# TensorE's loop in a scan over 64 chunks: two chunks a turn, closing after the attention products, with the seam before it merged

**Profile.** The page is one execution under the profiler, slowest core; times in us unless marked ns, Lnnn a source line. Parts: engine busy times, 40 slices in busy tenths (PEclk is TensorE's granted clock), DMA queues, the critical chain, the costliest instruction groups (busy, mean ns, idle before and its releaser), DMA issues.

```text
span 576.0 us, 30352 instructions
## 1 busy us (share of the span) xinstructions
PE 489.2 (85%) x12556; PEld 319.1 (55%) x12556; DVE 428.6 (74%) x1526; ACT 347.4 (60%) x1166; POOL 327.4 (57%) x590
## 2 busy tenths in 40 slices
PE   0699899998578988898888888888896699998996
PEld 0344344444466776777777666667675344455663
DVE  4756888898566588898888888888865667676552
ACT  3344444323366588888888899988765487553321
POOL 1276999989244366666665655566753677330112
PEclk9999999999677599999999999999978899998998
DMA  8300111112011111111111000101100500000223
GB/s 338 126 24 15 37 38 36 38 41 56 15 28 26 25 30 28 38 28 33 32 28 27 2 1 1 37 19 38 37 19 4 172 1 2 1 2 1 74 75 146
DMA packets 15136, 24.74 MB, mean 43 GB/s; under 512 B 4228, under 2 KB 4968, under 8 KB 15080
## 3 DMA queue, kind: packets, MB, share of 16 engines
q1 hardware_dynamic: 15080, 24.10, 13.7%
HBM read 11.50 MB, written 4.19 MB: 27 GB/s over the span
## 4 chain that ended last, share of the span: by engine, by line
PE 30%; DVE 25%; ACT 10%; issue 8%; POOL 1%; POOLq 0%; ACTq 0%
PE PS L1168 6%; PE PS L925 4%; PE PS L1256 3%; PE PS L907 3%; PE PS L361 3%; ACT work L1557 3%; DVE work L1342 2%; DVE work L1337 2%; DVE work L1323 2%; DVE work L1301 2%; PE PS L1153 2%; PE PS L1195 2%; DVE work L1320 2%; DVE PS L1339 2%; PE PS L1180 2%
## 5 line engine op out<-in xcount | busy, mean ns | idle before, releaser
L1168 PE MATMUL PS<-work 32*32 32x32 f32 x4064 | 61.1, 197 | 37.0 <-DVE work L1342 23.4
L1168 PEld LDWEIGHTS PS<-work 32*32 32x32 f32 x4064 | 55.6, 111 | 42.7 <-issue 42.2
L1412 POOL TENSOR_TENSOR work<-work,mask 128x256 f32<-128x256 f32 x64 | 46.7, 730 | 44.2 <-ACT work L1532 44.2
L1301 DVE TENSOR_REDUCE work<-work 128x4 f32<-128x128 f32 x64 | 18.3, 286 | 57.8 <-ACT work L1557 57.8
L512 PE MATMUL PS<-X,work 128*128 128x512 f32 x128 | 60.5, 618 | 0.3 <-ACT X L435 0.3
L1424 POOL TENSOR_TENSOR work<-work,lrh 128x4 f32<-128x4 f32 x64 | 12.9, 202 | 75.7 <-DVE work L1315 70.2
L1153 PEld LDWEIGHTS PS<-work 64*32 64x32 f32 x2048 | 35.0, 115 | 26.7 <-issue 25.5
L1153 PE MATMUL PS<-work 64*32 64x64 f32 x2048 | 46.2, 233 | 3.2 <-issue 2.3
L664 POOL TENSOR_TENSOR work<-work 128x512 f32<-128x512 f32 x32 | 43.9, 1372 | 8.1 <-DVE work L582 8.1
L1195 PE MATMUL PS<-cst 128*128 128x256 f32 x126 | 47.7, 462 | 0.0
L1180 PE MATMUL PS<-work 32*64 32x32 f32 x2016 | 44.7, 227 | 0.3 <-issue 0.3
(11 more groups left out here) (162 smaller groups left out, 1331.7 us busy)
## 6 DMA issues: line engine op xcount, KB each, us to landing
X<-in_x SPq DMA_DIRECT2D x4, 1024.0 KB, 8.0
TK<-KP SPq DMA_DIRECT2D x64, 64.0 KB, 1.9
X<-QP SPq DMA_DIRECT2D x64, 64.0 KB, 2.0
TK<-in_x SPq DMA_DIRECT2D x16, 256.0 KB, 2.8
out<-TK SPq DMA_DIRECT2D x16, 256.0 KB, 2.4
work<-in_rope SPq DMA_DIRECT2D x2, 512.0 KB, 9.2
cst<-in_consts SPq DMA_DIRECT2D x1, 289.0 KB, 4.9
work<-in_wk SPq DMA_DIRECT2D x1, 256.0 KB, 11.2
```

Source lines behind the costliest of these rows:

```text
L1168: mm = nc.tensor.matmul(PS[HD * a:HD * a + HD, bank, b * width:b * width + HD], AM[p][HD * a:HD * a + HD, b, part, :, :].rearrange("p e t ...
L1412: nc.gpsimd.tensor_tensor(AM[p].rearrange("p b s e t -> p (b s) e t"), S1[p].unsqueeze(2).broadcast_to([P, 2 * B, E, CS]), mask2.rearrange ...
```

**Old kernel.**

| what | value |
|---|---|
| median of 3 runs | 572.27 us (571.07 to 575.37) |
| the profiled execution's own time | 577.86 us |
| its span in the profile | 576.0 us |
| busy: TensorE, VectorE, ScalarE, GpSimd | 85%, 74%, 60%, 57% |
| mean granted clock | 0.943 |
| last update of chunk 0 to that of chunk 63 (VectorE, L1342) | 160.3 to 447.3 us |
| starts of the corrections in two neighbouring chunks (L1168) | 301.38 and 305.44 us |
| starts of the corrections four chunks apart | 176.03 and 201.28 us |

**Computes.**

```python
xn = ln(tokens(gn(x)))
XQ, XK, XV = rope(heads(xn @ q_w.T)), rope(heads(xn @ k_w.T)), heads(xn @ v_w.T)
eta = token_idx * sigmoid(xn @ lr_w + lr_b) / HD
def step(carry, inp):                       # 64 steps, one after the other
    W1c, b1c = carry
    xq, xk, xv, et = inp
    Z1 = xk @ W1c + b1c
    grad = ln_l2_bwd(Z1, xv - xk, g, bb)
    Attn1 = tril(xq @ xk.T)
    b1_bar = b1c - tril(et) @ grad
    Z1_bar = xq @ W1c - et * Attn1 @ grad + b1_bar
    W1n = W1c - (last_eta * xk).T @ grad
    b1n = b1c - (last_eta * grad).sum(-2, keepdims=True)
    return (W1n, b1n), xq + ln(Z1_bar, g, bb)
_, out = scan(step, (W1, b1), chunks)
x = x + ln(out, post_w, post_b) @ o_w.T
n = gn(x)
gs = descriptor(n, 5); gs = gs / sqrt(sum(gs * gs) + 1e-6)
return x + relu(W @ concat([n, gs]) + bias)
```

**Patch.** TensorE's run becomes: the bases of chunks 0 and 1, the query base of chunk 0, two fillers, the first corrections, updates and attention products; then a loop of 31 turns with two chunks each, in which a chunk begins with the next base and ends with the attention products and a filler; and behind the loop the last query base. The filler has 256 columns in the first chunk of a turn and 128 in the second, and waits for the current chunk's sum of squares instead of an earlier chunk's output rows. The state's first matmuls move into the first block, which gets three fillers and ScalarE's square-root table load at its end. The last block's target and transposes leave the first block and are done by VectorE in six pieces after chunks 1 to 6. ScalarE copies the first state ahead of the keys. VectorE transposes a finished output chunk straight into its place, and ScalarE's copies of it (`out_store`) and their buffer go.

```diff
                 permute(0, True)
                 with sp.Fori(1, NBLK) as i:
                     permute(i, False)
-                sp.wait_ge(s_kperm, NBLK * 128)
                 sp.wait_ge(s_sp2, 16)
             @block.tensor
             def _(pe):
+                def state_init():
+                    for k in range(J):
+                        nc.tensor.matmul(PS[:, WB + k, 0:B * HD].rearrange("p (b d) -> p b d", b=B), ident,
+                                         w0[:, k * HD:(k + 1) * HD].unsqueeze(1).broadcast_to([P, B, HD]),
+                                         start=True, stop=True, skip_group_check=True)
+                    nc.tensor.matmul(PS[:, BB, 0:B * HD].rearrange("p (b d) -> p b d", b=B), ident,
+                                     b0.unsqueeze(1).broadcast_to([P, B, HD]), start=True, stop=True,
+                                     skip_group_check=True).then_inc(s_state, 1)
+
                 def proj(i, m, first):
                     if m < 2 * J:
                         lhs = lambda j: wkv[:, j, m * P:(m + 1) * P]
...
                     for e in range(E):
                         for a in range(4):
                             mm = nc.tensor.matmul(
-                                PS[HD * a:HD * a + HD, 0, n * 8 * B:(n + 1) * 8 * B],
+                                PS[HD * a:HD * a + HD, 7, n * 8 * B:(n + 1) * 8 * B],
                                 ccol("spread", (n * E + e) * HD, HD),
                                 lrt.rearrange("p (k h) -> p k h", h=NH)[:, :, 4 * e + a],
                                 start=(e == 0), stop=(e == E - 1))
                 mm.then_inc(s_spread, 1)
+                state_init()
+
+                pe.wait_ge(s_ksw, NBLK * 2 * J)
+                for _ in range(3):
+                    nc.tensor.matmul(PS[:, 5, 256:512], ident, ccol("spread", 0, 256), start=True, stop=True,
+                                     skip_group_check=True)
             @block.vector
             def _(dve):
...
                 turn_rows(NBLK - 2)
                 dve.wait_ge(s_spread, 1)
                 nc.vector.tensor_copy(lrh.rearrange("p (s n) b -> p n s b", n=8),
-                                      PS[:, 0, 0:8 * 8 * B].rearrange("p (n s b) -> p n s b", n=8, b=B)
+                                      PS[:, 7, 0:8 * 8 * B].rearrange("p (n s b) -> p n s b", n=8, b=B)
                                       ).then_inc(s_lrh, 1)
-                finish_target(NBLK - 1)
-                turn_rows(NBLK - 1)
             @block.gpsimd
             def _(pool):
...
                         lrt.rearrange("p (s b h) -> p b s h", s=8, b=B)[:, 2 * k:2 * k + 2, :, :],
                         PS[:, 1 + k, :].rearrange("p (b s h) -> p b s h", b=2, s=8)[:, :, :, 0:NH], ACT.Sigmoid
                     ).then_inc(s_sig, 1)
+                nc.scalar.activation(sqrt_warm, eps5, ACT.Sqrt)
...
             @block.tensor
             def _(pe):
-                for k in range(J):
-                    nc.tensor.matmul(PS[:, WB + k, 0:B * HD].rearrange("p (b d) -> p b d", b=B), ident,
-                                     w0[:, k * HD:(k + 1) * HD].unsqueeze(1).broadcast_to([P, B, HD]),
-                                     start=True, stop=True, skip_group_check=True)
-                nc.tensor.matmul(PS[:, BB, 0:B * HD].rearrange("p (b d) -> p b d", b=B), ident,
-                                 b0.unsqueeze(1).broadcast_to([P, B, HD]), start=True, stop=True,
-                                 skip_group_check=True).then_inc(q["init"], 1)
-
                 def base(n, p, ready, state):
                     pe.wait_ge(q["init"], 1)
                     pe.wait_ge(q["kt2"], ready)
                     pe.wait_ge(q["qr"], ready)
-                    pe.wait_ge(q["kr"], min(n + 1, NC - 1) if isinstance(n, int) else ready)
-                    pe.wait_ge(q["wcopy"], state)
+                    pe.wait_ge(q["kr"], ready)
+                    pe.wait_ge(q["wcopy" if past(n, 1) else "w0"], state)
                     for b in range(B):
                         for k in range(J):
                             for a2 in range(2):
...
                                               start=False, stop=True, skip_group_check=True)
                     mm.then_inc(q["upd"], 1)
-                def filler(p):
-
-                    nc.tensor.matmul(PS[:, QB[p], 256:512], ident, ccol("spread", 0, 256), start=True, stop=True,
+                def filler(p, n=256):
+
+                    nc.tensor.matmul(PS[:, QB[p], 256:256 + n], ident, ccol("spread", 0, n), start=True, stop=True,
                                      skip_group_check=True)
-                def body(c, p):
+                def front(p, done, now, n):
                     o = 1 - p
-                    done, now, nxt = value(pe, c), value(pe, c + 1), value(pe, c + 2)
-                    before = value(pe, c - 1) if past(c, 2) else None
-                    if past(c, 1):
-                        pe.wait_ge(q["init"], 1)
-                        pe.wait_ge(q["gl"], done)
-                        pe.wait_ge(q["am"], done)
-                        pe.wait_ge(q["s1"], now)
-                        grads(ZW, ZB[p], o, 1).then_inc(q["corr"], 1)
-                        pe.wait_ge(q["init"], 1)
-                        pe.wait_ge(q["khx"], done)
-                        pe.wait_ge(q["bcopy"], done)
-                        update(o)
-                        grads(HD, QB[o], o, 0).then_inc(q["attn"], 1)
-                        if past(c, 2):
-                            pe.wait_ge(q["zq"], before)
-                        filler(p)
-                    else:
-                        base(0, 0, 1, 1)
-                    if not is_last(c):
-                        base(c + 1, o, nxt, now)
-                    else:
-                        pe_mean(pe, 0, True)
+                    pe.wait_ge(q["init"], 1)
+                    pe.wait_ge(q["gl"], done)
+                    pe.wait_ge(q["am"], done)
+                    pe.wait_ge(q["s1"], now)
+                    grads(ZW, ZB[p], o, 1).then_inc(q["corr"], 1)
+                    pe.wait_ge(q["init"], 1)
+                    pe.wait_ge(q["khx"], done)
+                    pe.wait_ge(q["bcopy"], done)
+                    update(o)
+                    grads(HD, QB[o], o, 0).then_inc(q["attn"], 1)
+
+                    pe.wait_ge(q["ss"], now)
+                    filler(p, n)
+
+                def query_base(p, now):
                     pe.wait_ge(q["init"], 1)
                     pe.wait_ge(q["qt2"], now)
                     pe.wait_ge(q["wcopy"], now)
-                    if past(c, 2):
-                        pe.wait_ge(q["zq"], before)
                     for b in range(B):
                         for k in range(J):
                             for a2 in range(2):
...
                                 mm = nc.tensor.matmul(
                                     PS[HD * a:HD * a + HD, QB[p], b * HD:b * HD + HD],
                                     QT2[p][r:r + 64, k * B + b, :, :].rearrange("p e t -> p (e t)"),
-                                    R[o][r:r + 64, k, b, 0:HD], start=(b == 0), stop=False,
+                                    R[1 - p][r:r + 64, k, b, 0:HD], start=(b == 0), stop=False,
                                     skip_group_check=True)
                     mm.then_inc(q["qbase"], 1)
-                run_chunks(pe, body)
+                base(0, 0, 1, 1)
+                base(1, 1, 2, 1)
+                query_base(0, 1)
+                for _ in range(2):
+                    filler(1)
+                front(1, 1, 2, 256)
+
+                with nc.Fori(0, NC // 2 - 1, engines=(mybir.EngineType.PE,), hint_back_edge=True) as two:
+                    for k in range(2):
+                        c, p = two * 2 + (1 + k), 1 - k
+                        now, nxt = (value(pe, c + n) for n in (1, 2))
+                        base(c + 1, 1 - p, nxt, now)
+                        query_base(p, now)
+                        front(1 - p, now, nxt, 128 * (2 - k))
+                query_base(1, NC)
+                pe_mean(pe, 0, True)
                 pe.wait_ge(q["gl"], NC)
                 pe.wait_ge(q["am"], NC)
                 grads(HD, QB[1], 1, 0).then_inc(q["attn"], 1)
...
                 def out_turn(c):
                     dve.wait_ge(q["zn"], c + 1)
-                    nc.vector.transpose(ZT.rearrange("p b d -> p (b d)"), ZN.rearrange("p b d -> p (b d)")
-                                        ).then_inc(q["zt"], 1)
+                    nc.vector.transpose(
+                        TT.rearrange("p e (b n) -> p b e n", b=B)[:, :, :, c * CS:(c + 1) * CS],
+                        ZN.rearrange("p b (e t) -> p b e t", e=E)).then_inc(q["ot"], 1)
                 def body(c, p):
                     zb = PS[:, ZB[p], 0:B * ZW].rearrange("p (b n) -> p b n", b=B)[:, :, 0:HD]
...
                     if past(c, 1):
                         out_rows(c - 1, 1 - p)
```

(57 more changed lines are left out.)

**Effect.** Faster: a run takes 2.9% less time than it did.

The changed kernel took 560.33 us, median of 4 runs (553.40 to 565.92), against 573.79 us for the kernel before (4 runs). The ratio of the two is 0.9707, with a 95% interval of 0.9659 to 0.9755: 2.9% faster. Two of the changed kernel's four runs, more than 1.5% above its fastest, are left out of the ratio, which is why it is lower than 560.33 / 573.79 = 0.977 and rests on two runs. The profiled execution took 558.46 us, with a span of 556.6 us and a mean granted clock of 0.957 (before: 577.86, 576.0 and 0.943).

A forecast was written before the change was run, and what follows sets the result against it. The prediction took a ring of TensorE's corrections, ScalarE's square and VectorE's steps to set each chunk's length in the scan. Gains of 3 + 2.5 + 5 + 4.5 = 15 us gave 557 us, range 548 to 567.

The forecast's parts named there:

- the sum of 15 us: Whole kernel: gains of 3, 2.5, 5 and 4.5 us added up, giving 557 us.
- a ring of waits: Inside the scan: TensorE's corrections, ScalarE's square, VectorE's steps and back were said to set the length of a chunk.
- the turn: Where TensorE's loop jumps back: 15 x 0.40 = 6 us saved off the critical path, net gain booked as 3 us.
- The exit: Where TensorE's loop is left: 3.40 us of standing within the corrections, moved behind the last update, 2.5 us gained.
- the delay of the next base: Behind the moved jump back: the next base comes an estimated 0.1 to 0.5 us later.
- the slack of the attention scores: In the scan: scores were copied about 0.2 us before they were needed.
- the halved filler: At the moved jump back, after the attention products: half the filler there was to take 0.35 us less.
- The first pass and the clock: First pass of the long unrolled loop: a shorter loop avoids half clock at 184 to 188; 9 us at even odds, 4.5 us.
- The seam between the two program blocks: Between the blocks: target, transposes and table load move, first base no longer queues; 3.7 + 1.3 + 1.5 less 1.5, 5 us.
- the six pieces of VectorE work: Early chunks of the scan: the moved target and transposes were to cost about 1.5 us.
- a clock that sinks under the thinner filler: Scan, slow side: two more low-clock stretches of 9 us, part of a 586 us case given little weight.
- ScalarE's copies of the finished output chunks: In the scan: the copies that ScalarE loses were called off the critical path, with no gain booked.

**Why the prediction was right, and which of its terms were not.**

**The total.** I forecast 557 us and faster by over 1%, with a range of 548 to 567. The median of the runs was 560.33 us, and the ratio gives 0.9707 x 573.79 = 557.0 us. Direction, size and range held, but the sum of 15 us was put together from terms that were off both ways. That it fits to within a few us is partly luck.

**The main cause of the gain is TensorE's loop.** With its old form alone put back into the changed kernel, the time rose from 0.9707 to 0.9936 of the kernel before, 13 (give or take 4) of the 16.8 us that the change is worth by the ratio; the medians of all runs differ by 10.7 us. The length of a chunk is set by a ring of waits, from TensorE's corrections over ScalarE and VectorE back to the next corrections, and the loop acts on it in two ways, each of which was seen by itself. One is the place of the turn, the point where the loop jumps back: between the query base and the corrections a turn costs 0.35 us of the chunk (0.40 in the kernel before), 4.1 us for the turns of the four-chunk loop after its first pass and at most 8.8 us for all turns of a two-chunk loop; behind the attention products it costs 0 to 0.02 us. The other is the length of the loop: one of four chunks lost 4.0 to 5.4 us in chunks 5 to 8, wherever it turned back, and one of two chunks at most 0.4. The exit at the old place adds 3.1 to 3.2 us.

**The turn, forecast as 6 us saved and 3 us given back.** This step was mis-sized twice. The 6 us were 15 turns of 0.40 us. The old loop turned back 14 times, and two of these turns lay in chunks of 4.6 us, where the corrections wait 0.88 us for ScalarE in any case; that leaves 12 x 0.40 = 4.8 us, and 4.1 us were measured for 11 of them with the old loop put back. And nothing was given back. I put the delay of the next base at 0.1 to 0.5 us, and the slack of the attention scores, which come out of it, at 0.2. The delay is 0.16 us, and stays within the slack: the corrections' idle time shrank from 0.36 to 0.21 us, and still ended with VectorE. The term was 4 to 5 us, not 3. I also credited the halved filler with easing the turn by 0.35 us. That was the wrong size, as a filler of 128 columns lasts 0.49 us and one of 256 lasts 0.70, so the half is 0.21; and it did not ease anything: with the full filler the base starts just as soon (0.78 us after the filler's start), because the turn's own gap is the longer of the two, and chunks take 4.06 us.

**The exit, forecast as 2.5 us.** Put back ahead of the corrections, with the old loop or with one of two chunks, it made one chunk 3.1 to 3.2 us longer (TensorE stands 2.8 to 2.95 us), and in the old loop the next ran at half clock for 2 us more. At the new place the last chunks take 4.06 us. I expected part of it to come back in the output of the last chunks, and that can't be read off: what follows the scan took 128.7 us before and 131.1 after, and between 129.5 and 133.7 in the other kernels built on the changed one, in no order of their loops. It was longer than before in all of them, so the profiles hand back 1 to 5 us there; no run shows why.

**The first pass and the clock, forecast as 9 us at even odds, 4.5 us.** The mechanism was right and came true in full in the profiles: chunks 5 to 8 took 25.25 us before and 16.71 after, 8.5 less, 0.4 of it a turn. With the old loop back it was 5.4 us. The order is gap first, clock after. In the kernel before TensorE stood 0.69 and 1.14 us, and the clock (the number behind the count of instructions in the windows of 4 us) fell after that:

```profile
175.52 0.33 PE L1232 MATMUL PS<-work 64*32 64x32 f32 x15 [0.69 <-issue]
...
179.75 1.04 PE L1153 MATMUL PS<-work 64*32 64x64 f32 x28 [1.14 <-issue]
```

```profile
176.00:180.00 4.00, 2.82 (x123) 0.98 0.16 37
180.00:184.00 4.00, 3.72 (x124) 0.50 0.17 39
```

With the old loop put back it stood 1.81 us in the window of 172 to 176 us, where the clock was 1.00, and the clock was 0.62 in the next.

**The seam between the two program blocks, forecast as 5 us net (3.7 + 1.3 + 1.5 - 1.5).** In the profile the first gradient comes 7.4 us earlier than before. Of that 1.55 us were there before the seam; the engines meet 2.7 us earlier for its own part, where I had 3.7; from the meeting to the first base it is 1.55 us less, and from there to the gradient 1.55 us less again. The three fillers that I added end 0.7 us after VectorE's last work there and may have held the meeting up by that; no run leaves them out by themselves. With the old seam put back the first gradient comes 5.5 to 7.4 us later, and the six pieces of VectorE work that moved into the scan (the last block's target and its transposes) cost far less than the 1.5 us that I took off: the four that ran at full clock made chunk 4 last 4.14 us and chunks 5 to 7 4.21 to 4.22 instead of 4.06, 0.5 us in all. The runs put the whole seam at 0.4 points, 2.5 us, with overlapping intervals; the trace and the runs together leave 2 to 7 us.

**What the sum left out.** A second stretch at half clock near the end of the scan was there before and after, and it was longer after: chunks 57 to 63 took 35.8 us, where 29.4 is to be had. That hid some 6 us of gain in the profiled execution, and may be part of the spread from 553 to 566 us. I had named a clock that sinks under the thinner filler as a way to the slow side and gave it little weight, because TensorE had kept the full clock where it was busy 78%. That risk may have come true in part, and the runs leave it open. In the changed kernel the clock sank behind 1.18 us of waiting for GpSimd, whose two additions for the output stage (L1470, from 388.81 us, 2.50 us long) come between its pieces of the scan there:

```profile
391.76 0.49 PE L1193 MATMUL PS<-cst 128*128 128x128 f32 x2
393.44 1.08 PE L1151 MATMUL PS<-work 64*32 64x64 f32 x32 [1.18 <-POOL work L1424]
```

The kernel with four chunks a turn at the new place has the same half filler and the same gap there, and kept its clock (1.00 in the window of the gap, and in the next):

```profile
401.29 0.65 PE L1151 MATMUL PS<-work 64*32 64x64 f32 x32 [1.18 <-POOL work L1427]
```

```profile
400.00:404.00 4.00, 2.65 (x135) 1.00 0.04 13
```

So the gap alone doesn't decide it. All three kernels with a half filler in every second chunk lost the clock at this place (gaps of 1.18, 1.19 and 1.32 us), and one of them, with the output copies put back, also in the middle of the scan, behind no wait over 0.88 us and at a cost of 2.8 us. The four with full fillers in at least three of four chunks kept it at this place (gaps of 0.70 to 1.18 us); of these, the one with a half filler in every fourth chunk lost 1.3 us in chunks 42 and 43. But the kernel before, with full fillers throughout, lost it too (1.12 us), and each has one profile.

**ScalarE's copies of the finished output chunks, which the change takes away,** were called off the ring, and are: with them put back the ratio was 0.9686, and chunks 9 to 40 took 130.72 us against 130.79.

**The instructions.** That the gaps in a first pass, at an exit and at a turn are the wait for instructions is argued, not shown: the profile lists those of a first pass and of an exit as issue, once as a release by work that the base doesn't read. What supports it is that they stand where code runs for the first time or is jumped to, and that the queue of instructions brought 0.38 MB in 23 packets in all three kernels with a loop of four chunks and 0.29 MB in 18 in all five with one of two. The Trainium skill, in "Runtime: NRT & Kernel Launch", section "Instruction fetch mechanics", says that a taken branch to a target outside the two pages at hand has to wait until the target page is fetched; the loss of 0.35 us at a turn fits that, but no run shows which pages were at hand. The same section calls the cost of crossing from one block of instructions to the next mostly hidden. If the gaps in first passes and at exits, 0.7 to 3.4 us each, are such crossings, they were not hidden here; no run separates that.

**What to carry to other kernels.**

Put the point where a loop turns back, and the point where it is left, behind work that the critical ring doesn't need at once, and read the slack there from the idle time of the next instruction that waits for the other engine (0.36 us before, 0.21 left after). Count turns only where the ring sets the time: the two in chunks that waited for ScalarE cost nothing. Count the first pass of a loop as a cost of its own: a loop half as long saved 4 to 5 us here, as gaps of 0.7 to 1.8 us in the long one's first pass were followed by a stretch at half clock. Try each trim of such a change by itself: the halved filler bought nothing, and may have cost clock.

**What the runs showed of the hardware that was not expected.**

- The start of the work behind a turn did not depend on the work ahead of it: 0.79 us from the start of a filler of 128 columns, 0.78 us from that of one of 256.
- A gap at the exit of a loop was about as long after 31 passes of two chunks (2.95 us) as after 15 of four (2.82 us, and 3.40 us in the kernel before).
- Gaps of the same length, 1.18 us, behind the same half filler at the same place of the program, left the clock at 0.59 and then 0.50 in the changed kernel, and at 1.00 with a loop of four chunks that turns back at the same place.
- A turn of a loop on the ring, 0.35 us elsewhere, cost nothing in chunks where the engine waited 0.88 us for another in any case.
